# Filler matmuls ahead of the first q and k product, an early square root, and a new order of every engine

## The diff under test

PE's table gets eleven `warm` steps: nine ahead of everything (27 matmuls), two more (6 matmuls) just ahead of the first `a_qk`. POOL zeroes `warm_in` second instead of late. ACT gets a new step ahead of its first work on x, a square root of the constant `eps` into a tile of which nobody reads the value. All five tables are in new orders, that of the loads on SP too.

```diff
+                elif name == "sqrt_table":
+                    act.wait_ge(zeros, nth(POOL_ORDER, ZEROS, ("eps", 0)))
+                    act.activation(warm_exp[:, :], eps[:, :], ACT.Sqrt)
...
 PE_ORDER = [
-    ("emb_scale", 0), ("x_turn1", 0), ("emb_shift", 0), ("x_turn1", 1), ("x_turn0", 0), ("a_qk1", 0), ("x_turn0", 1),
+    ("warm", 0), ("warm", 3), ("warm", 5), ("warm", 6), ("warm", 100), ("warm", 101), ("warm", 102), ("warm", 103),
```

The end of SP's loads now has `b0` and then `in0` (`stage<-in_b_rows`, `th<-in_w_inT`), where `in0` stood ahead of `b0`. The steps of the loads of before and now are:

```diff
-    ("load", "emb"), ("load", "x0a"), ("load", "w_qk0"), ("load", "wo_a"), ("load", "w_qk1"), ("load", "qka"),
-    ("load", "up1"), ("load", "wout"), ("load", "up0"), ("load", "w_v"), ("load", "down0"), ("load", "in1"),
-    ("load", "wv"), ("load", "in0"), ("load", "b0"), ("b_move", 0), ("b_move", 1), ("load", "down1"), ("f_store0", 0),
+    ("load", "emb"), ("load", "x0a"), ("load", "w_qk0"), ("load", "w_qk1"), ("load", "qka"), ("load", "up1"),
+    ("load", "w_v"), ("load", "wo_a"), ("load", "in1"), ("load", "up0"), ("load", "wv"), ("load", "wout"),
+    ("load", "down0"), ("load", "b0"), ("load", "in0"), ("b_move", 0), ("load", "down1"), ("b_move", 1),
```

More of the change, by code:

```diff
@@ L82 @@
 SP_ORDER = [
-    ("load", "emb"), ("load", "x0a"), ("load", "w_qk0"), ("load", "wo_a"), ("load", "w_qk1"), ("load", "qka"),
-    ("load", "up1"), ("load", "wout"), ("load", "up0"), ("load", "w_v"), ("load", "down0"), ("load", "in1"),
-    ("load", "wv"), ("load", "in0"), ("load", "b0"), ("b_move", 0), ("b_move", 1), ("load", "down1"), ("f_store0", 0),
-    ("f_store1", 0), ("f_store0", 1), ("f_store1", 1),
+    ("load", "emb"), ("load", "x0a"), ("load", "w_qk0"), ("load", "w_qk1"), ("load", "qka"), ("load", "up1"),
+    ("load", "w_v"), ("load", "wo_a"), ("load", "in1"), ("load", "up0"), ("load", "wv"), ("load", "wout"),
+    ("load", "down0"), ("load", "b0"), ("load", "in0"), ("b_move", 0), ("load", "down1"), ("b_move", 1),
+    ("f_store1", 0), ("f_store0", 0), ("f_store0", 1), ("f_store1", 1),
 ]
 PE_ORDER = [
[4 rows of a table removed]
-    ("a_pv0", 1), ("v2_mm", 0), ("r_turn", 0), ("r_mm", 1), ("b_k", 0), ("b_v0", 0), ("b_q", 0), ("r_turn", 1),
[6 rows of a table removed]
+    ("warm", 0), ("warm", 3), ("warm", 5), ("warm", 6), ("warm", 100), ("warm", 101), ("warm", 102), ("warm", 103),
+    ("warm", 105), ("emb_shift", 0), ("emb_scale", 0), ("x_turn1", 0), ("x_turn0", 0), ("warm", 106), ("warm", 117),
[10 rows of a table added]
 ]
 ACT_ORDER = [
[11 rows of a table removed]
+    ("load", "x0b"), ("load", "consts"), ("load", "x1"), ("sqrt_table", 0), ("x_root1", 0), ("x_root0", 0),
[10 rows of a table added]
 ]
 DVE_ORDER = [
-    ("x_norm1", 0), ("g_col", 0), ("v_ones", 0), ("cols", 0), ("x_norm0", 0), ("scale_cols", 0), ("x_norm1", 1),
[13 rows of a table removed]
+    ("x_norm1", 0), ("masks", 0), ("cols", 0), ("x_norm0", 0), ("shift_cols", 0), ("scale_cols", 0), ("x_scale0", 0),
[13 rows of a table added]
 ]
 POOL_ORDER = [
[4 rows of a table removed]
+    ("eps", 0), ("warm_zero", 0), ("half", 0), ("mt_zero", 0), ("x_shift0", 1), ("x_shift1", 1), ("r_rms", 0),
[3 rows of a table added]
 ]
```

## The computation

```python
# block 1: adaptive norm, attention over 32 tokens of a sequence, 16 heads of 16
scale, shift = split(cond @ W_emb + b_emb)
xn = rms_norm(x, g_norm) * (1 + scale) + shift
q, k, v = split(xn @ W_qkv)              # per head: q, k also rms-normalised (g_q, g_k)
o = softmax(q @ k.T / 4) @ v
h0 = o + o @ W_out
# block 2, on h0: causal attention feeds only a small modulation of the gate
h = rms_norm(h0, ln2_w)                  # the attention uses ln1_w
mod = 0.1 * tanh(attention(rms_norm(h0, ln1_w)) @ A)
gate = silu(h @ W_in.T + mod * (h @ A) @ B)
y = h0 + (gate * (h @ W_up.T)) @ W_down.T
out = x + y
```

## Where the time went without the edit

| | us |
|---|---|
| median of 2 runs | 104.26 (103.5 and 105.01) |
| the profiled execution's own time | 104.2 |
| its span on the slowest core (2) | 102.4 |
| spans of the 8 cores | 98.1 to 102.4 |
| PE busy on core 2 | 86.3 (84%) |
| DVE, ACT, POOL busy on core 2 | 60.7, 53.1, 30.1 |

### One profiled run, no edit

The page is one execution under the profiler, slowest core; times in us unless marked ns, Lnnn a source line. Parts: engine busy times, 40 slices in busy tenths (PEclk is TensorE's granted clock), DMA queues, the critical chain, the costliest instruction groups (busy, mean ns, idle before and its releaser), DMA issues.

```text
span 102.4 us, 2545 instructions; the slowest of 8 cores (98.1 to 102.4 us)
## 1 busy us (share of the span) xinstructions
PE 86.3 (84%) x1016; PEld 72.9 (71%) x1016; DVE 60.7 (59%) x136; ACT 53.1 (52%) x115; POOL 30.1 (29%) x32
## 2 busy tenths in 40 slices
PE   0045599997989399969899999999999999999990
PEld 0045554346757167759769968999999999999980
DVE  0005591999887666594277679758597050369541
ACT  1346502979999943796999981464201322222000
POOL 2000000400000000329905650039944990315500
PEclk9999999999999975999999999999999999999999
DMA  0889995000099300000503110222500000030003
GB/s 15 241 247 262 307 318 201 0 0 3 16 218 350 136 13 0 6 0 0 154 6 116 49 41 6 102 41 71 190 11 6 0 0 0 0 102 6 0 0 102
DMA packets 6394, 8.55 MB, mean 83 GB/s; under 512 B 656, under 2 KB 4880, under 8 KB 6384
## 3 DMA queue, kind: packets, MB, share of 16 engines
q1 hardware_dynamic: 5824, 7.92, 25.2%
q10 hardware_dynamic: 560, 0.49, 2.0%
HBM read 7.35 MB, written 1.05 MB: 82 GB/s over the span
## 4 chain that ended last, share of the span: by engine, by line
PE 66%; DVE 13%; DMA 9%; issue 4%; ACT 3%; POOL 1%; ACTq 1%; DVEq 0%; POOLq 0%
PE b_banks L537 12%; PE gate_up_banks L537 11%; DMA xa<-in_x 9%; PE down_bank L775 6%; PE x_bank L775 6%; PE a_banks L591 3%; PE b_banks L524 3%; PE a_banks L537 3%; DVE ss L932 2%; DVE qk L940 2%; DVE wqkv_lo L369 2%; PE down_bank L530 2%; PE a_banks L524 2%; PE down_bank L524 2%; PE b_banks L544 1%
## 5 line engine op out<-in xcount | busy, mean ns | idle before, releaser
L358 POOL TENSOR_TENSOR gl<-gu,gh 128x512 fp32r<-128x512 f32 x7 | 9.0, 1294 | 19.0 <-ACT gh L383 12.2
L553 PE MATMUL b_banks<-kp 128*128 128x16 f32 x16 | 3.6, 367 | 6.4 <-DMA kp<-in_emb_in 6.4
L553 PEld LDWEIGHTS b_banks<-kp 128*128 128x128 f32 x16 | 3.6, 330 | 6.4 <-DMA kp<-in_emb_in 6.4
L319 POOL TENSOR_SCALAR ssr<-ssr 128x2 f32<-128x2 f32 x2 | 0.4, 220 | 23.1 <-ACT z L824 23.0
L858 DVE STREAM_TRANSPOSE pT<-z 128x512 f32<-128x512 f32 x8 | 5.4, 694 | 1.9 <-POOL z L336 1.5
L406 DVE RECIPROCAL rrx<-root_x 128x1 f32<-128x1 f32 x4 | 0.6, 160 | 9.7 <-ACT root_x L802 9.7
L332 POOL TENSOR_TENSOR xm<-xm,shiftT 128x256 f32<-128x256 f32 x2 | 1.2, 616 | 16.9 <-DVE xm L925 16.9
L383 ACT ACTIVATE kp<-a_banks,kmask 128x256 f32<-128x256 f32 (+1 forms) x12 | 5.8, 557 | 0.0
L981 DVE SCALAR_TENSOR_TENSOR th<-th,gate_up_banks 128x512 f32<-128x512 f32 x4 | 2.7, 678 | 4.7 <-ACT th L835 4.7
L591 PE MATMUL a_banks<-wqk,xm 128*128 128x512 f32 x8 | 5.4, 814 | 0.0
L367 POOL TENSOR_TENSOR wup_lo<-stage,wup_hi 128x1024 fp32r<-128x1024 f32 x2 | 4.8, 2382 | 2.0 <-ACT wup_hi L383 2.0
(11 more groups left out here) (239 smaller groups left out, 316.3 us busy)
## 6 DMA issues: line engine op xcount, KB each, us to landing
stage<-in_w_upT SPq DMA_DIRECT2D x2, 512.0 KB, 11.2
stage<-in_w_downT SPq DMA_DIRECT2D x2, 512.0 KB, 6.4
kp<-in_emb_in SPq DMA_DIRECT2D x1, 528.0 KB, 5.6
stage<-in_qka SPq DMA_DIRECT2D x1, 528.0 KB, 10.7
wqk<-in_w_qkv SPq DMA_DIRECT2D x2, 256.0 KB, 9.2
gu<-in_w_inT SPq DMA_DIRECT2D x1, 512.0 KB, 7.8
th<-in_w_inT SPq DMA_DIRECT2D x1, 512.0 KB, 10.3
kept<-vs SPq DMA_DIRECT2D x2, 256.0 KB, 2.0
```

What stands on the lines that cost most here:

```text
L358: eng.tensor_tensor(gl[:, c % 2], gu[:, c % 2], raw(gh[:, c % 2]), ALU.subtract).then_inc(f_lo[c % 2], 1)
L553: mm = pe.matmul(Bb[:, i, m * B:(m + 1) * B], w_emb[i][:, k, m * P:(m + 1) * P], condT[:, k, :], start=(k == 0), stop=(k == KT - 1))
```

## On the chip

The kernel now needs 2.2% less time.

The changed kernel takes 101.03 us (median of 11 runs, 100.7 to 102.92), the kernel before 104.32 beside it: a ratio of 0.978 [0.9736, 0.9825]. Run again on another chip it gave 101.17 us and 0.9777 [0.9741, 0.9813]. The forecast was 100.4 us in 98.8 to 103.0.

A forecast was written before the change was run, and what follows sets the result against it. PE's own work bounds the last 55 us, so only its start can move. On core 1, 101.2 - 2.8 - 2.6 + 0.9 + 1.4 = 98.1; plus 0.5 for spread and 1.8 between span and time, 100.4 us; range 98.8 to 103.0.

The forecast's parts named there:

- First part: Up to the first product: early square-root table load and reordered VectorE work start it at 12.0 for 14.77, 2.8 us less.
- Second part: Block 0's product, turn and product: with PE at 2.4 GHz they take 3.7 us for 6.28, 2.6 us less.
- my first rival: The clock falls again before the first product: 1.7 us more per product, 102.3 us (up to 103.8 for both); chance 0.22.
- the 0.5 for the spread: Added to the sum on core 1, in case another of the eight cores ends up behind it: 0.5 us.
- Third part: From the second product to the second attention, which begins at 41.1: 0.9 us more than a plain shift to 40.2.
- The scores at 31.75: Start before the change of what the prediction called the last scores of the first kind, 10.7 us after the second product's end.
- Fourth part: The second attention: its gaps close up and PE waits for ScalarE's copies of k and the move of v, 1.4 us more.
- The waits that I named: In the second attention: PE waits 1.0 us for ScalarE's copies of k for block 1, 0.4 for the move of v.
- The last line of the prediction: Sign of being wrong: a stall like core 2's on one core, unpriced by any step, adding up to 3 us.
- The late landing of `in0`: Rival: ScalarE waits for `in0` before block 1's copies of k; landing at 51.6 gives 103.6 us; slower than before: chance 0.06.
- the signs named: If right: first product near 12.0 on all cores, 1.7 us long; second attention near 41, its block 1 scores waiting about 1 us.
- The too careful walk: Rival: PE's waits of the fourth part don't appear and the spread is smaller, 98.8 us; faster still: chance 0.14.

The follow-up runs named there:

- the second profile: Profile of the changed kernel itself, unchanged, from its repeat run on another chip: 101.17 us, ratio 0.9777.

## Looking back

### Why the prediction was right, and where it was not

**Time:** 101.03 for 100.4 us, inside the range. What bounds the kernel was read rightly: PE's work from the second attention on stayed, and what moved is when it begins.

**First part, mechanism right, size off by 0.6 us.** 11.38 for 12.0. Two terms were too large. The three casts take 0.6 us (8.16 to 8.77) and not 1.17, though in the earlier trace rows nothing else stands between them; what made them slower there is open. And the rows landed 0.5 us earlier, with ScalarE on them at 6.75 for 7.22. VectorE's wait for the second transpose (0.23) takes a part back. The early root is shown by the run without it (0.4 to 1.05 us). One term was missing: the part has no price for the conditioning's sixteen products, and cold they would have made VectorE wait, as with fillers of 16 columns.

**Second part, the clock: the step that failed.** "With PE at 2.4 GHz when the first product starts" holds on cores 1, 3 and 4, and the 3.7 us are 3.79 on core 1. On the other five the clock falls between 8 and 10.5 us, and of 2.6 us 0.3 are left on the slowest. What the fillers give the slowest core comes ahead of the product instead, in the conditioning, and there the prediction had put nothing. This is my first rival, to which I gave 0.22 as an accident of one execution. It isn't one: in all 17 runs of the changed kernel that the two ratios count the slowest core had a mean clock of 0.965 or 0.966. With eight cores and loads that land at different times, the late ones are always there, and they set the time. Its price, 1.7 us a product and 1.9 in the sum, was a little low (0.3 in place of 2.6 is 2.3); my 102.3 was too high, since the first part gave 0.6 more, the fourth cost 0.7 less, and the 0.5 for the spread was not needed, since the slowest core is the very one that lost its clock. These three made up for most of the failed step; that the time came out near is luck.

**Third part right:** +1.0 for +0.9, and its inner points too (the scores 10.8 us behind the products for 10.7, 9.1 from there to the end of `r_mm` for 9.1). The scores at 31.75, which the prediction calls the last, are the third of four; 28.18 is the same one.

**Fourth part, right in sign, twice too large:** +0.7 for +1.4. The waits that I named are not what costs. PE's waits on core 7 (total, times, longest) show neither ScalarE nor the move of v:

```profile
PE gate_up_banks L641 <- DVE pT L862: 1.5, 1, 1.5
...
PE x_bank L585 <- DVE tok L387: 0.8, 1, 0.8
...
PE b_banks L714 <- DVE pT L862: 0.2, 1, 0.2
```

The chain that ended last runs here through ScalarE and POOL's splits of weights instead:

```profile
48.56 1.12 ACT wup_hi L384
49.75 2.54 POOL wup_lo L368
52.29 2.35 POOL win_lo L368
54.64 2.03 POOL z L337 x2
...
57.53 0.73 PE b_banks L714 x48
```

PE catches up with POOL just at `b_pv`, with 0.2 us of waiting. Of the 0.7, PE's busy time has 0.5 (52.9 us for 52.5) and its idle time 0.2; what lengthened the busy time I did not take apart.

**What the prediction had no place for.** It priced the fillers at their time alone, nothing. They also lengthen PE's program by 66 instructions, which moves the fetches of its pieces against every other transfer. In this kernel this went well with the new orders and loads (the piece starts 0.2 to 0.9 us ahead of the copy's issue), and badly with the old (+4.8% for fillers alone). The forecast had left the copy's 2.1 us as they were, and that they stayed is luck too: with 66 instructions fewer it took 3.25 to 4.03. The last line of the prediction, on a stall like core 2's for which no step had a price, named the symptom; the new loads removed it.

**The other rivals.** The late landing of `in0` did not happen: ScalarE weighs it at 49.84 us on core 7 without a wait. Of the signs named, that the first product would start near the same time on all cores did not hold (9.68 to 11.47). The too careful walk was right on the fourth part's waits and on the spread.

**Open.** What in the stretch from 6 to 10 us makes the clock fall on one core and not on another is not settled: filling the gap between the transposes did not keep it, one group more did on most cores. No run takes the new orders of the engines apart. Together with the early root and the new loads, with the copy undisturbed and the front cold, they are worth 0.6% (fillers of 16 columns, 0.9941), so most of the 2.2% is the clock's. And the 1.2 to 1.5 us between a piece's landing and PE's restart have no record.

### What to carry to other kernels

Work that only warms TensorE has to reach the product that it is meant for on the core whose data come last; judge it there, and look too at what runs in between, since here most of its worth was in the small products ahead. More of it is not always better: four further groups made the first product fast on every core, and the kernel was no faster for it. Count the instructions that an edit adds ahead of everything else: look in the trace for the instruction queue's packets and keep them off big loads and off short copies that PE waits for. Two edits of an already tuned kernel can each be worth less than nothing alone (no fillers +1.8%, fillers alone +4.8%) and 2.2% together.

### What the runs showed of the hardware

- The instruction queue moved 16 KB packets, eight per core in every profile, of 0.9 to 2.2 us each. One that started within 0.1 to 1.5 us of a 256 KB copy's issue made that copy 0.6 to 2.0 us longer. Where one was fetched under four weight loads, PE stood still for up to 4.9 us in the middle of an operation and went on 1.2 to 1.5 us behind its landing.
- A clock that has not yet risen doesn't show in the granted clock: before, core 1 had 1.00 from 10 to 17 us while its product took 3.78 us, as long as core 7's now at 0.58. The durations must be read beside it.
- The clock of 2.4 GHz was reached within the 27 front fillers (they end at 6.2 us on core 1 and 6.4 on core 7, where 16 small products then take 1.86 and 1.96 us), and lost on core 7 within 3 us of their end, with no wait of PE longer than 0.81 us in between. It was lost as well behind a single wait of 1.46 us at 36 to 37 us, on three cores of the second profile and not on the others.
- A square root started 0.01 us behind its 1.28 us table load; with the load taken out of the path the kernel gained 0.4 to 1.05 us, so no further cost of the switch was seen. The Trainium skill, ScalarE: Activation LUTs, What ACT_TABLE_LOAD costs, gives about 2.66 us for a switch; these runs don't show it.
